# Second fields moved to partitions 32 to 95, and layer 2 of chunk 0 begun behind its own layer 1, in a kernel of three interaction layers

**Profile.** The page is one execution under the profiler, slowest core; times in us unless marked ns, Lnnn a source line. Parts: engine busy times, 40 slices in busy tenths (PEclk is TensorE's granted clock), DMA queues, the critical chain, the costliest instruction groups (busy, mean ns, idle before and its releaser), DMA issues.

```text
span 344.6 us, 6014 instructions; the slowest of 8 cores (338.6 to 344.6 us)
## 1 busy us (share of the span) xinstructions
PE 325.3 (94%) x2058; PEld 296.3 (86%) x2058; DVE 279.2 (81%) x242; ACT 193.9 (56%) x317; POOL 268.7 (78%) x184
## 2 busy tenths in 40 slices
PE   8478769998999999999999999999999999999997
PEld 8377759987789999998989899999999999999895
DVE  1255659698899897979898989989899899999740
ACT  5147454554457473828484756657474647474533
POOL 5543939999988999898999999898987656668560
PEclk9969998999999999999999999999999999999999
DMA  5567995859999999999999899988999999630000
GB/s 112 160 162 156 231 201 117 194 99 224 206 229 200 228 192 242 188 216 212 248 209 233 206 233 202 218 175 175 215 228 221 177 216 210 156 115 0 2 0 0
DMA packets 37196, 60.37 MB, mean 175 GB/s; under 512 B 21421, under 2 KB 26457, under 8 KB 37166
## 3 DMA queue, kind: packets, MB, share of 16 engines
q1 hardware_dynamic: 34430, 59.31, 77.5%
q0 software_dynamic: 2560, 0.66, 2.2%
q10 hardware_dynamic: 176, 0.02, 0.1%
HBM read 59.00 MB, written 0.97 MB: 174 GB/s over the span
## 4 chain that ended last, share of the span: by engine, by line
PE 76%; DMA 3%; issue 2%; ACT 2%; DVE 2%; SPq 1%; DVEq 0%; ACTq 0%
PE z_xk L764 13%; PE z_xk L771 13%; PE z L764 12%; PE z L753 11%; PE z L771 11%; PE z L786 6%; PE z_xk L786 6%; DMA x_three<-x_rows 3%; DVE prod L695 2%; PE z_xk L869 1%; SPq L421 1%; ACT high L593 1%; PE z L790 0%; PE z_xk L790 0%; ACT xk L538 0%
## 5 line engine op out<-in xcount | busy, mean ns | idle before, releaser
L488 POOL TENSOR_TENSOR low<-prod,high 128x768 fp32r<-128x768 f32 x96 | 180.9, 1899 | 29.4 <-ACT high L593 26.9
L593 ACT ACTIVATE high<-prod 128x768 fp32r<-128x768 f32 (+2 forms) x128 | 106.1, 843 | 85.8 <-DVE prod L695 80.7
L461 POOL DMA_INDIRECT emb<-in_table_dram,rows_sb x80 | 86.6, 1083 | 33.0 <-issue 11.4
L695 DVE TENSOR_TENSOR prod<-xh,xk 128x1280 f32<-128x1280 f32 x64 | 93.3, 1478 | 13.2 <-ACT xk L538 8.3
L695 DVE TENSOR_TENSOR prod<-xh,z_xk 128x1280 f32<-128x1280 f32 x64 | 93.3, 1479 | 9.7 <-POOL low L488 7.5
L764 PE MATMUL z<-prod,w_whole 128*128 128x256 f32 x224 | 60.1, 385 | 3.8 <-ACT direct L538 2.4
L771 PE MATMUL z<-high,w_high 128*128 128x256 f32 x192 | 60.2, 343 | 0.4 <-ACT high L593 0.4
L771 PE MATMUL z_xk<-high,w_high 128*128 128x256 f32 x192 | 58.8, 337 | 0.0
L764 PE MATMUL z_xk<-prod,w_whole 128*128 128x256 f32 x224 | 58.8, 378 | 0.0
L753 PE MATMUL z<-prod,w_sb 117*128 117x256 f32 (+1 forms) x224 | 54.7, 384 | 1.9 <-DVE prod L695 1.9
L721 DVE TENSOR_TENSOR low<-prod,high 128x1024 fp32r<-128x1024 f32 x32 | 47.7, 1490 | 3.4 <-ACT high L593 2.3
(11 more groups left out here) (85 smaller groups left out, 284.8 us busy)
## 6 DMA issues: line engine op xcount, KB each, us to landing
xh<-x_rows SPq DMA_DIRECT2D x105, 320.0 KB
pair<-x_rows SPq DMA_DIRECT2D x45, 273.0 KB
xh<-x_rows SPq DMA_DIRECT2D x15, 256.0 KB
x_three<-x_rows SPq DMA_DIRECT2D x45, 39.0 KB
emb<-in_table_dram,rows_sb POOLq DMA_INDIRECT x80, 4.1
xh<-in_W_top_dram SPq DMA_DIRECT2D x2, 512.0 KB, 4.2
xh<-x_rows SPq DMA_DIRECT2D x15, 64.0 KB
xh<-in_w_dram SPq DMA_DIRECT2D x2, 448.0 KB
```

Of the source, the lines that this page charges most:

```text
L461: pool.indirect_dma_start(emb[:, at, :], None, table, bass.IndirectOffsetOnAxis(ap=rows_sb[:, at:at + 1], axis=0)).then_inc(s_gather[at // ...
L488: pool.tensor_tensor(low_sub(s), prod_sub(s), high_sub(s).bitcast(F32), ALU.subtract).then_inc(s_low, 1)
L593: act.activation(high_sub(s)[:, 0:both, :], prod_sub(s)[:, 0:both, :], ACT.Copy).then_inc(s_high, 1)
L695: dve.tensor_tensor(prod_tiles(n), one, other.unsqueeze(1).broadcast_to([rows, many, W]), ALU.mult).then_inc(s_prod, 1)
```

**Timings so far.**

| what | value |
|---|---|
| median of three runs | 344.63 us |
| the profiled execution's own time | 346.4 us |
| its span, slowest core (others 338.6 to 344.0) | 344.6 us |
| TensorE matmul busy | 325.3 us (94%) |
| VectorE busy | 279.2 us (81%) |
| GpSimd busy | 268.7 us (78%) |
| ScalarE busy | 193.9 us (56%) |
| DMA moved | 60.37 MB, mean 175 GB/s |

**Task.**

```python
# inputs: (B, 39 fields, D=16), gathered from 39 tables; W of layer 0: (39, 39, 128), of layers 1 and 2: (39, 64, 128)
x0 = xk = inputs
for idx, (W, b) in enumerate(params):             # three layers
    z = einsum('bhd,bkd,hks->bsd', x0, xk, W) + b[None, :, None]
    z = relu(z)
    if idx != 2:
        xk = z[:, :64, :]; direct.append(z[:, 64:, :])
    else:
        direct.append(z)
z = sum(concatenate(direct, axis=1), axis=-1)     # (B, 256)
h = relu(concatenate([z, dense_ctx], axis=1) @ W_top1 + b_top1)
h = relu(h @ W_top2 + b_top2)
y = h @ W_top3
```

**Modification.** Five things. (1) The first field of a pair lies on partitions 0 to 31 and 96 to 127, the second on 32 to 95; the loads of `xh` and of the weights are cut to fit, so a group of `xh` takes three or four DMAs for two or three. (2) The weights come in other pieces, with fewer waits between them, and the whole tiles of layer 2 behind the store of x0 of chunk 1. (3) Layer 2 of chunk 0 begins right behind layer 1 of chunk 0, and falls back by steps until it lies a chunk behind from chunk 3 on. (4) VectorE also makes the low part of the last group of layer 1 of chunk 0, and TensorE adds the lagging low sums before layer 2 of chunk 0 and right behind layer 1 of chunks 1 and 2. (5) 10 instead of 20 matmuls bridge TensorE's wait ahead of layer 1 of chunk 0.

```diff
-BRIDGE = 20
+BRIDGE = 10
+QUARTERS = [(0, 0), (QUARTER, P - QUARTER), (HALF, HALF), (P - QUARTER, QUARTER)]
 def sequence():
-        if c in (1, 2):
-            order += [Group(2, c - 1, part) for part in range(2)] + after + [Group(2, c - 1, part) for part in range(2, PARTS)]
-        else:
-            order += after + [Group(2, c - 1, part) for part in range(PARTS if c else 0)]
+    behind = {0: layer2(0, 0, 2) + layer0(1) + layer2(0, 2, 3), 1: layer2(0, 3) + layer0(2) + layer2(1, 0, 2),
+              2: layer0(3) + layer2(1, 2)}
+    order = layer0(0)
+    for c in range(CHUNKS):
+        order += [Group(1, c, part) for part in range(PARTS)]
+        order += behind[c] if c in behind else layer0(c + 1) + layer2(c - 1)
-def is_dves(part):
-    return part == 0
+def is_dves(g):
+    return g.part == 0 or (g.layer == 1 and g.chunk == 0 and g.part == PARTS - 1)
-            pieces = [(0, 0, 2 * part * GT, GT), (HALF, 0, (2 * part + 1) * GT, many)]
-            return pieces + [(HALF, many, 2 * part * GT + many, 1)] * (many < GT)
+            some = [(QUARTER, HALF, 0, (2 * part + 1) * GT, many), (0, QUARTER, 0, 2 * part * GT, GT),
+                    (P - QUARTER, QUARTER, 0, 2 * part * GT, GT)]
+            return some + [(QUARTER, HALF, many, 2 * part * GT + many, 1)] * (many < GT)
...
+            def load_whole(i):
+                for to, of in QUARTERS:
+                    sp.dma_start(w_whole[to:to + QUARTER, i * WHOLES:(i + 1) * WHOLES, :],
+                                 w12[of:of + QUARTER, 2 * SPLITS + i * WHOLES:2 * SPLITS + (i + 1) * WHOLES, :]
+                                 ).then_inc(s_whole[i], 16)
             sp.wait_ge(s_first[0], 16)
-            load_stage(0, 0)
+            load_stage(0)
             sp.wait_ge(s_w0, 32)
-            load_stage(0, 1)
-            sp.wait_ge(s_stage[0][0], 16)
-            load_whole(0, 0)
...
+            load_whole(0)
+            sp.wait_ge(s_stage[0], STAGE_LOADS * 16)
+            load_stage(1)
             store_x0(1)
+            load_whole(1)
@@ ScalarE
+                if n == last_of(1, 0):
+                    split_weights(1)
                 for c in range(CHUNKS):
-                    if c and n == first_of(0, c) - (3 if c > 1 else 1):
+                    if c and n == first_of(0, c) - (3 if c > 3 else 1):
                         copy_x0(c)
-                    if c and n == min(last_of(1, c) + LAG + 2, first_of(2, c) - 1):
+                    if n == min(last_of(1, c) + LAG + 2, first_of(2, c) - 1):
                         activate1(c)
@@ VectorE
+                mine = n and GROUPS[n - 1].layer and is_dves(GROUPS[n - 1])
+                needed = n == first_of(2, 0)
+                if mine and needed:
+                    lows(n - 1)
+                    low_weights(1)
                 multiply(n)
@@ TensorE
+                if n in (first_of(2, 0), first_of(2, CHUNKS - 1)):
+                    while lagging:
+                        sum_lows(lagging.pop(0))
...
+                while lagging and (lagging[0] <= n - LAG or (lagging[0] == n - 1 == last_of(1, GROUPS[n - 1].chunk)
+                                                             and GROUPS[n - 1].chunk in (1, 2))):
+                    sum_lows(lagging.pop(0))
+                lagging.append(n)
```

More of the change, by code:

```diff
@@ L27 @@
 HALF = S // 2
+QUARTER = S // 4
 ROWS = 256
@@ L97, with layer0, layer2 @@
 SEL_PARTS = 7
+QUARTERS = [(0, 0), (QUARTER, P - QUARTER), (HALF, HALF), (P - QUARTER, QUARTER)]
+STAGE_LOADS = len(QUARTERS) + 2
 def sequence():
-    order = [Group(0, 0, part) for part in range(len(PARTS0))]
+    def layer0(c):
+        return [Group(0, c, part) for part in range(len(PARTS0))] if c < CHUNKS else []
+    def layer2(c, first=0, last=PARTS):
+        return [Group(2, c, part) for part in range(first, last)]
+    behind = {0: layer2(0, 0, 2) + layer0(1) + layer2(0, 2, 3), 1: layer2(0, 3) + layer0(2) + layer2(1, 0, 2),
+              2: layer0(3) + layer2(1, 2)}
+    order = layer0(0)
     for c in range(CHUNKS):
         order += [Group(1, c, part) for part in range(PARTS)]
-        after = [Group(0, c + 1, part) for part in range(len(PARTS0))] if c + 1 < CHUNKS else []
-        if c in (1, 2):
-            order += [Group(2, c - 1, part) for part in range(2)] + after + [Group(2, c - 1, part) for part in range(2, PARTS)]
-        else:
-            order += after + [Group(2, c - 1, part) for part in range(PARTS if c else 0)]
-    return order + [Group(2, CHUNKS - 1, part) for part in range(PARTS)]
+        order += behind[c] if c in behind else layer0(c + 1) + layer2(c - 1)
+    return order + layer2(CHUNKS - 1)
 GROUPS = sequence()
@@ L144, in pools_until @@
 def pools_until(n):
-    return sum(m <= n and not is_dves(GROUPS[m].part) for m in SUBS)
+    return sum(m <= n and not is_dves(GROUPS[m]) for m in SUBS)
 def dves_until(n):
-    return sum(m <= n and is_dves(GROUPS[m].part) for m in SUBS)
+    return sum(m <= n and is_dves(GROUPS[m]) for m in SUBS)
 def tiles_in(g):
@@ L252, in build @@
         s_w0 = sem("w0_loaded")
-        s_stage = [[sem(f"w_stage_loaded{i}_{part}") for part in range(2)] for i in range(PIECES)]
-        s_whole = [[sem(f"w_whole_loaded{layer}_{part}") for part in range(2)] for layer in (1, 2)]
+        s_stage = [sem(f"w_stage_loaded{i}") for i in range(PIECES)]
+        s_whole = [sem(f"w_whole_loaded{layer}") for layer in (1, 2)]
         s_ident = sem("identity_made")
@@ L307, in xh_slot, with pieces @@
             return (c * PARTS + part) % SLOTS
-        def halves(part):
+        def pieces(part):
             many = GT - is_stacked(part)
-            pieces = [(0, 0, 2 * part * GT, GT), (HALF, 0, (2 * part + 1) * GT, many)]
-            return pieces + [(HALF, many, 2 * part * GT + many, 1)] * (many < GT)
+            some = [(QUARTER, HALF, 0, (2 * part + 1) * GT, many), (0, QUARTER, 0, 2 * part * GT, GT),
+                    (P - QUARTER, QUARTER, 0, 2 * part * GT, GT)]
+            return some + [(QUARTER, HALF, many, 2 * part * GT + many, 1)] * (many < GT)
         def xh_loads(c, part):
-            return 16 * len(halves(part)) * (c // AHEAD + (c % AHEAD > 0))
+            return 16 * len(pieces(part)) * (c // AHEAD + (c % AHEAD > 0))
         def loads_of(c):
@@ L349, in _, with load_stage @@
             sp.dma_start(w0_swapped[0:ROWS0], w0_swp).then_inc(s_w0, 16)
-            def load_stage(i, part):
+            def load_stage(i):
                 first, last = i * SPLITS, (i + 1) * SPLITS - 1
[L354 to L357, removed]
+                for to, of in QUARTERS:
+                    sp.dma_start(stage[i][to:to + QUARTER, 0:SPLITS - 1], w12[of:of + QUARTER, first:last, :]
+                                 ).then_inc(s_stage[i], 16)
                 for lo in (0, HALF):
                     sp.dma_start(stage[i][lo:lo + HALF, SPLITS - 1:SPLITS], w12[0:HALF, last:last + 1, :]
[L360 to L365, removed]
+                                 ).then_inc(s_stage[i], 16)
+            def load_whole(i):
+                for to, of in QUARTERS:
+                    sp.dma_start(w_whole[to:to + QUARTER, i * WHOLES:(i + 1) * WHOLES, :],
+                                 w12[of:of + QUARTER, 2 * SPLITS + i * WHOLES:2 * SPLITS + (i + 1) * WHOLES, :]
+                                 ).then_inc(s_whole[i], 16)
             sp.wait_ge(s_first[0], 16)
-            load_stage(0, 0)
+            load_stage(0)
             sp.wait_ge(s_w0, 32)
-            load_stage(0, 1)
-            sp.wait_ge(s_stage[0][0], 16)
-            load_whole(0, 0)
[L374 to L383, removed]
+            load_whole(0)
+            sp.wait_ge(s_stage[0], STAGE_LOADS * 16)
+            load_stage(1)
             def store_x0(c):
@@ L419, in load_xh @@
                 slot = xh_slot(c, part)
-                for lo, t, field, many in halves(part):
-                    sp.dma_start(xh[lo:lo + HALF, slot, t:t + many, :],
-                                 bass.AP(x0_rows, x0_at(c, field), [[0, HALF], [1, many * W]])
+                for lo, rows, t, field, many in pieces(part):
+                    sp.dma_start(xh[lo:lo + rows, slot, t:t + many, :],
+                                 bass.AP(x0_rows, x0_at(c, field), [[0, rows], [1, many * W]])
                                  ).then_inc(s_xh[slot], 16)
             store_x0(1)
+            load_whole(1)
             for c in range(1, AHEAD):
@@ L483, in _ @@
                 pool.wait_ge(s_high, s + 1)
-                if not is_dves(GROUPS[SUBS[s]].part):
+                if not is_dves(GROUPS[SUBS[s]]):
                     if s >= LOWS:
@@ L506, in _ @@
                            pick_from(0, [[1, T0], [T0, JT], [1, FIELDS]]), ACT.Copy).then_inc(s_pick, 1)
[L507 to L513, removed]
+            for at, many, second in ((0, QUARTER, 0), (QUARTER, HALF, GT), (P - QUARTER, QUARTER, 0)):
+                act.activation(pick_xh.rearrange("p (n t k) -> p n t k", t=GT, k=P)[:, :, :, at:at + many],
```

(46 more changed lines are left out.)

**Outcome.** Slower: a run takes 1.2% more time than it did.

The changed kernel takes 349.87 us (median of five runs, 348.6 to 363.56) against 345.13 us before (five runs, 344.46 to 346.3): ratio 1.0116, 95% interval 1.0081 to 1.0151. Faster was forecast, and the time lies above the range. (In some executions, the one of 363.56 us among them, a die of the chip ran at a lower granted clock: ratios leave these out, and two later experiments, in which it was so in every execution, are compared by the cores of the other die.)

The account below looks back on a forecast made before the run. The prediction took TensorE to bound the kernel, with gains possible only in the first 100 us. Its terms, 1.4 - 0.6 + 0.9 + 2.3 + 0.5 = 4.5 us won, gave 340.1 us, range 335.5 to 344.0 us.

Parts of the forecast that it names:

- The frame: Whole kernel: TensorE is busy all 80 us from 120 to 200 us, so only the first 100 us can win.
- The gap ahead of layer 2: Chunk 0: new gap of 3.3 us for 4.7 us of old ones, 1.4 us won, less 0.6 us for chunk 1.
- 4.7 us of old gaps: TensorE idle 4.3 us between 40 and 50 us and 0.4 us in the next 10.
- The clock: TensorE, 40 to 50 us: granted clock of 0.83 loses 1.7 us; shorter idle time wins back half, 0.9 us.
- The transfers: 80 to 100 us: idle 2.8 us hangs on a 10.65 us xh transfer; spreading loads over partitions wins 2.3 us.
- The shorter bridge and the loads: Ahead of layer 1 of chunk 0: the shorter bridge, with the steady stretch, brings perhaps 0.5 us.
- The slower side: Start: weights delay chunk 0's lookups and layer 2's gap grows, 3 us, transfers no faster: 347 us; slower had chance 0.10.
- the second half of the cause: Ahead of layer 2: its split weights come late, so the gap grows past the old ones; 3 us with the lookups' delay.

Follow-up runs that it names:

- two later experiments: Kernel before with new partitions alone: 346.6 us against 343.4 us on the other die; with new partitions and weight loads, old order, bridge of 20: 345.7 us against 343.4 us.

**Why the prediction was wrong.**

It forecast 4.5 us less; the kernel became 4.7 us slower by the medians. The frame held: between 100 and 300 us TensorE is idle in neither kernel, but for 0.8 us on one core of the kernel before, and all is decided in the first 100 us. The terms did not.

**The gap ahead of layer 2 (counted as a gain of 1.4 us less 0.6 us): the step that failed, and the main cause.** The prediction put a new gap of 3.3 us, relu, product and rounding, in place of 4.7 us of old ones. The relu and product wait was about right, 2.6 us. What was left out is that the sums of layer 1 must be complete first, and that GpSimd makes two of the four low parts (what is left of a product when its rounded high part is taken off). Before, it could be late: layer 0 of chunk 1 came next and needed none of them. With layer 2 directly behind, TensorE waited for a low part, 2.7 us in the mean of the cores and 3.7 us on the slowest, core 4. There the first high part that GpSimd needs was ready at 30.2 us, but GpSimd issued lookups until 34.07 us and had two low parts of 1.85 and 2.62 us and another lookup still to do; TensorE could go on at 40.3 us. On the one core where the low parts were in time there was no such wait, the clock stayed at 1.00 from 30 to 320 us, and the core took 342.6 us for 346.8 us.

With all low parts of this layer made by VectorE, and nothing else changed, the kernel took 345.28 us, ratio 0.9989 to the kernel before, against 1.0116: the loss was gone. The layer's sums were complete 4.7 us earlier and layer 0 of chunk 1 began 4.1 us earlier in the mean of the cores, 0.9 us of it by an earlier start of layer 1 in that profile; from there to layer 0 of chunk 4 both take 51.6 us.

The gain that was counted against the gap did not come either. Behind the start of layer 0 of chunk 1, up to layer 0 of chunk 4, TensorE was idle for 6.2 us before and for 6.0 us after the change. That layer 2 of chunk 0, moved to the front, was missing there as filling would explain it, but no run tests this. So even without the wait for GpSimd the kernel was only as fast as before. The 4.7 us of old gaps were also those of the slowest core; between 40 and 50 us the mean of the cores was 2.8 us where that core had 4.3 us.

**The clock (counted as 0.9 us won): wrong sign.** The two gaps, 3.7 and 2.6 us close together on core 4, were followed by the lower of TensorE's two levels, 1.2 for 2.4 GHz: the granted clock was 0.57 from 40 to 50 us, and cores spent 9.5 us at half clock between the start of layer 1 and 110 us, against 3.8 us before. From layer 1 of chunk 0 to layer 0 of chunk 4 the same work kept TensorE busy 2.3 us longer; that is what the clock cost as far as the traces show, next to 3.9 us more of idle time. In the first two groups of layer 2 it was about 1.1 us: 5.2 us in the mean, 4.1 us on the one core at full clock. Dummy matmuls in the two gaps kept the clock up and brought these groups down to 2.9 us, but 20 of them took 4.4 us in a gap of 2.6 us, so the kernel took 348.97 us (ratio 1.0076, an interval that overlaps that of the change).

**The transfers (counted as 2.3 us won): right about the transfer, wrong about the path.** The loads of the fields do land sooner. These are groups of DMA issues between 60 and 100 us on core 4, with KB each and the median us from issue to landing; first the kernel before, then the changed one:

```profile
xh<-x_rows SPq DMA_DIRECT2D x15, 320.0 KB, 9.0
xh<-x_rows SPq DMA_DIRECT2D x3, 256.0 KB, 12.3
```

```profile
xh<-x_rows SPq DMA_DIRECT2D x6, 320.0 KB, 6.6
xh<-x_rows SPq DMA_DIRECT2D x19, 160.0 KB, 6.9
```

Over cores 4 to 7, from 60 to 110 us, the median fell from 9.6 to 7.3 us; it stayed at 9.6 us with the new order on the old partitions and was 7.7 us with the old order on the new partitions and loads. The Trainium skill, page "SBUF — State Buffer", section "Door 1: The DMA port swizzle (why `[64,N]` ≈ `[32,N]`)", gives a rule from which partitions 0 to 63 are reached through 8 of 16 DMA ports and 32 to 95 through all 16. By that rule these loads should speed up, and the trace agrees: among loads of the same 320 KB the median fell from 9.0 to 6.6 us. How much of it belongs to the smaller pieces beside them and to their order, no run separates. But TensorE's idle time between 80 and 100 us did not fall with it: 1.7 us before and 1.8 us after in the mean of the cores (2.8 and 2.3 us on the slowest core of each). The prediction had read a 10.65 us transfer in the chain as their cause. On the core that it came from, TensorE's waits there were 1.6 us for a low part of GpSimd and 1.2 us for a product, and with the new loads and the old order both waits stood on all eight cores, 1.6 and 1.2 us. In the changed kernel the chain of core 4 from 64 to 84 us runs through GpSimd and holds no transfer (start, us, what):

```profile
64.23 0.96 POOL emb L463
...
65.20 1.84 POOL low L490
...
67.20 0.96 POOL emb L463
...
68.17 1.84 POOL low L490
...
71.70 1.99 POOL emb L463
...
73.70 1.84 POOL low L490
```

**The shorter bridge and the loads (counted as part of 0.5 us won).** The new loads and the shorter bridge, with the old order, cost 0.39% (347.39 us) though layer 1 of chunk 0 began 4.3 us earlier. Layer 0 of chunk 1 began at 39.3 us as before: it waits for chunk 1's pairs from memory, whose time did not move. The early start became a longer gap, and cores spent 8.3 us at half clock for 3.8 us. With the bridge of 20 put back a profile of four cores shows layer 0 of chunk 1 at the same 39.2 us and 4.3 us at half clock, but the times of that run scatter too widely to prove the gain. The order alone cost 0.44% (347.49 us). The two halves add up to 0.83%; together they cost 1.16%, and the intervals are too wide to tell whether the rest is more than noise. A cause for more than the sum was seen: with the new loads GpSimd's fifteenth lookup was issued later (31.5 us for 29.7 us in the mean of the cores; 30.7 to 31.1 us in three more kernels with these loads and the short bridge, 30.2 us with the new order on the old loads), and TensorE's wait for the low part was 2.7 us in the mean instead of 1.8 us with the order alone (3.7 and 2.8 us on core 4).

**The slower side.** The prediction's strongest way to a slower time, 347 us, named the lookups held up by the weight loads, and they were (by 1.8 us at the fifteenth, by 0.9 us where GpSimd begins its first low part). It took the late split weights for the second half of the cause; they were ready at 38.6 us on core 4, before the relu at 42.2 us. Slower was given a chance of 0.10, too small for a case in which three engines must end their part of a layer before the next can begin and only two of them had been followed.

What stays open: how much of the cost of the loads is the bridge, the partitions or the weights' order. Making the partitions new and keeping the old cuts delayed chunk 1 through SyncE, and so did not separate them. Nor was it tried to hold the lookups back until the low parts are made, so how much of GpSimd's delay is the lookups is read from the timeline and not from a run.

**What to carry to other kernels.**

When a dependent stage is moved right behind its producer, list every engine that contributes to the last value and look where each of them is in its own queue at that moment; work that could be late without harm, like low parts behind lookups, becomes the path. Ask also what the moved stage had been filling where it stood. An earlier start is worth nothing if the next stage waits for an arrival whose time is fixed: look at what ends the following gap, and count the clock that a longer gap costs. A transfer in the chain is the cause of an idle stretch only if the engine's own waits in that stretch name it too.

**What the runs showed of the hardware.**

A low part of 128x768 takes 0.95 us on VectorE and 1.85 us on GpSimd when the other engine does nothing of the kind beside it. On core 4 of the changed kernel GpSimd's second one took 2.62 us, where VectorE's split of the weights (36.69 to 38.57 us) ran beside it from 37.61 us on; and VectorE's own took 2.09 us (34.68 to 36.77 us), where GpSimd's first one ran beside it until 35.94 us. The Trainium skill, page "GPSIMD Engine Reference", section "8. Key points", says that GpSimd shares its SBUF interfaces with VectorE and is contended by VectorE's instructions with two SBUF inputs; all these operations read two SBUF tiles, and the 0.77 us and 1.14 us agree with it. The products, whose second input lies in PSUM, did not do this: in the changed kernel 499 low parts of GpSimd met no low part and no split on VectorE, most of them ran beside a product, and each took 1.81 to 1.87 us.

From 60 to 110 us, while the field loads run, an indirect lookup took a median of 8.3 us to land in the kernel before and 7.5 us in the changed one (cores 4 to 7). On the DMA engines the faster landing hardly shows: on core 4 the first hardware queue took 78.9% of 339.9 us before and 76.6% of 346.8 us after, 268 and 266 us.

Twenty float32 matmuls of 128x128 by 128x128 at full clock took 4.4 us and show as 40 records.
